# ScalarE normalises all blocks but the first two, POOL none: the opening of a fused attention and feed-forward layer

**Trace summary.** One profiled execution on the slowest core, in us unless ns is written; L12 is line 12 of the kernel. 1 busy time (PEld: TensorE's weight loads), 2 busy tenths in 40 slices (PEclk: granted clock), 3 DMA queues, 4 the chain that ended last, 5 costly groups with the idle time before them and its releaser, 6 DMA issues.

```text
span 444.6 us, 7614 instructions
## 1 busy us (share of the span) xinstructions
PE 395.0 (89%) x2916; PEld 156.4 (35%) x2916; DVE 279.9 (63%) x558; ACT 334.2 (75%) x456; POOL 153.1 (34%) x216
## 2 busy tenths in 40 slices
PE   4799588798889998899988989989899899999995
PEld 3465312332222241122221321211223366566664
DVE  3999685728925419993154589867223585766665
ACT  1165378678988969899969799999998655656561
POOL 4576076960322023402020060110201345555452
PEclk9699769799999999999999999999999999999999
DMA  6500001100100000110000011110000000101011
GB/s 212 114 1 0 2 3 59 38 2 1 47 19 9 26 1 0 49 54 19 25 4 24 25 49 50 46 63 10 25 0 1 26 0 1 48 1 49 1 47 49
DMA packets 15563, 13.37 MB, mean 30 GB/s; under 512 B 6048, under 2 KB 12960, under 8 KB 15520
## 3 DMA queue, kind: packets, MB, share of 16 engines
q1 hardware_dynamic: 14272, 12.20, 8.6%
q10 hardware_dynamic: 1248, 0.59, 0.5%
HBM read 6.50 MB, written 2.10 MB: 19 GB/s over the span
## 4 chain that ended last, share of the span: by engine, by line
PE 39%; ACT 32%; issue 14%; DVE 11%; POOL 2%; DMA 1%; POOLq 0%; DVEq 0%; ACTq 0%
ACT probs L528 31%; PE pp L1099 12%; PE pp L1053 10%; PE pp L1036 5%; PE pp L1115 5%; PE pp L1000 3%; POOL probs L457 1%; DMA x<-in_L_attn_x_dram 1%; DVE stats L576 1%; PE pp L965 1%; ACT stacks L301 1%; PE pp L1082 1%; PE pp L1072 1%; DVE probs L797 1%; PE pp L969 1%
## 5 line engine op out<-in xcount | busy, mean ns | idle before, releaser
L528 ACT ACTIVATE probs<-pp 128x1024 f32<-128x1024 f32 (+3 forms) x320 | 256.9, 968 | 30.4 <-PE pp L1036 30.0
L1053 PE MATMUL pp<-probs,vst 128*32 128x512 f32 (+3 forms) x1280 | 153.0, 550 | 3.2 <-POOL probs L457 2.1
L457 POOL TENSOR_SCALAR_AFFINE_SELECT probs<-probs 128x256 f32<-128x256 f32 x128 | 61.3, 492 | 222.9 <-ACT probs L528 221.1
L1036 PE MATMUL pp<-stacks 64*128 64x512 f16 (+3 forms) x640 | 107.3, 364 | 26.8 <-ACT probs L528 12.7
L1036 PEld LDWEIGHTS pp<-stacks 64*128 64x128 f16 x640 | 26.9, 94 | 163.3 <-ACT probs L528 135.7
L480 POOL TENSOR_TENSOR probs<-probs 128x512 f32<-128x512 f32 x28 | 42.7, 1525 | 35.7 <-ACT probs L549 35.6
L1099 PE MATMUL pp<-xh,qkv 128*128 128x512 f16 x128 | 48.5, 379 | 1.4 <-DVE probs L890 1.4
L1099 PE MATMUL pp<-xl,qkv 128*128 128x512 f16 x128 | 48.5, 379 | 0.0
L540 ACT ACTIVATE probs<-pp 128x512 f32<-128x512 f32 x32 | 19.1, 597 | 30.3 <-PE pp L1099 30.1
L1053 PEld LDWEIGHTS pp<-probs,vst 128*32 128x32 f32 x1280 | 25.7, 108 | 44.0 <-issue 28.6
L890 DVE TENSOR_TENSOR probs<-probs,pp 128x512 f32<-128x512 f32 x32 | 21.9, 685 | 20.3 <-ACT probs L540 17.4
(11 more groups left out here) (147 smaller groups left out, 392.4 us busy)
## 6 DMA issues: line engine op xcount, KB each, us to landing
x<-in_L_attn_x_dram SPq DMA_DIRECT2D x4, 512.0 KB, 9.6
w<-in_L_ffn_w_gate_up_dram SPq DMA_DIRECT2D x8, 256.0 KB, 2.7
ynum<-yraw SPq DMA_DIRECT2D x16, 128.0 KB, 2.7
yden<-yraw SPq DMA_DIRECT2D x16, 128.0 KB, 2.8
out_dram<-x SPq DMA_DIRECT2D x3, 512.0 KB, 3.0
w<-in_L_ffn_w_proj_dram SPq DMA_DIRECT2D x4, 256.0 KB, 3.3
out_dram<-x SPq DMA_DIRECT2D x4, 128.0 KB, 1.8
wqkv<-in_L_attn_Wq_dram ACTq DMA_DIRECT2D x1, 256.0 KB, 8.9
```

Of the source, the lines that this page charges most:

```text
L457: nc.gpsimd.affine_select(out=v, in_=v, compare_op=ALU.is_ge, fill=0.0, base=0, pattern=[[0, 2], [1, BLK]], channel_multiplier=-1).then_in ...
L528: nc.scalar.activation(probs_v[:, n % PRING, 2 * p:2 * p + 2, off:CH], pair(SLOT[("S", n, p)])[:, :, off:CH], ACT.Exp, scale=exp_scale).th ...
L1036: ins = mm(pair(SLOT[u])[:, j, off:CH], kst[rows, i, BLK * s:BLK * (s + 1)], qst[rows, c % 2, RATIO // 2 * i + p, off:CH], start=True, sto ...
L1053: ins = mm(acc(i)[32 * r:32 * r + 32, off:CH], vst[:, s, i, :], probs_v[:, n % PRING, r, off:CH], start=s == 0, stop=n == LASTV[(c, i)])
```

**Old kernel.**

| | us |
|---|---|
| median of 3 runs | 446.93 |
| lowest, highest | 446.34, 448.25 |
| the profiled execution, own time | 446.48 |
| its span in the profile | 444.6 |
| busy in the span: PE | 395.0 |
| ACT | 334.2 |
| DVE | 279.9 |
| POOL | 153.1 |

**Task.**

```python
x = L0_attn_x                                   # 1 x 2048 x 256, float32
xn = _layernorm(x)                              # (x - m) / sqrt(v + 1e-5)
# attention: 16 heads of 16, 4 key/value groups
q, k, v = xn @ Wq + bq, xn @ Wk + bk, xn @ Wv + bv
q_hat = q / (norm(q) + 1e-6); k_hat = k / (norm(k) + 1e-6)
q_r, k_r = rope(q_hat * alpha * sqrt(16)), rope(k_hat)
scores = where(causal, q_r @ k_r^T / sqrt(16), -inf)
attn_out = softmax(scores) @ v @ Wo + bo
# feed-forward: ternary weights in groups of 64
gate, up = xn @ ternary(w_gate_up)^T
ffn_out = rms_norm(silu(gate) * up) @ ternary(w_proj)^T
out = x + attn_out + ffn_out
```

**Modification.** ScalarE normalises blocks 2 to 15, VectorE blocks 0 and 1, POOL none. ScalarE squares the first chunk's rows out of PSUM. VectorE rotates and splits all four blocks of the first chunk; the second chunk's squares move behind the first chunk's turns. The turn of the keys comes last of five units, and VectorE copies it. The projection weights load on SyncE's queue behind the first chunk of x, the rotation tables behind the second; alpha loads first on ScalarE's queue.

```diff
@@ -34,8 +34,8 @@
 WARM = [22, 12]
 BOUND_OK = 40.0
 TURN_AHEAD = [[1], [], [2, 3], [4], [5], [6], [7], []]
-POOL_BLOCKS = [1, 0, 0, 0]
-UNITS = [1, 2, 3, 0, 4]
+ACT_NORMAL = tuple(range(2, NBLK))
+UNITS = [1, 2, 3, 4, 0]
 NT = len(UNITS)
 TURN_IN_0 = {15: 2}
 PAIRS = NBLK // 2
@@ -216,8 +217,6 @@
         v_ready = sem("v_ready")
         bias_in, bias_ready = sem("bias_in"), sem("bias_ready")
         squared = sem("squared")
-        scaled = sem("scaled")
-        pool_split = sem("pool_split")
         stack_ready = sem("stack_ready")
         turned = sem("turned")
         turned_out = sem("turned_out")
@@ -326,23 +325,19 @@
                 [128, b1 - b0, QKH, D]), ALU.mult))
             link(eng.tensor_tensor(mine, mine, heads(rb)[:, b0:b1], ALU.add))
-        def split(eng, link, b0, b1, cast):
-
-            q, k = heads(ra)[:, b0:b1, 0:HEADS], heads(ra)[:, b0:b1, HEADS:QKH]
-            cast(qslot(b0, b1, 0), q)
-            link(cast(kslot(b0, b1, 0), k))
-            eng.tensor_tensor(qslot(b0, b1, 2), q, qslot(b0, b1, 0), ALU.subtract)
-            link(eng.tensor_tensor(kslot(b0, b1, 1), k, kslot(b0, b1, 0), ALU.subtract))
-
         @block.sync
         def _(sp):
             for c in range(NCH):
                 sp.dma_start(x[:, BPC * c:BPC * (c + 1), :], x_v[:, BPC * c:BPC * (c + 1), :]).then_inc(x_in[c], 16)
-            for dst, src, w in ((bo[:, :], bo_d, C), (alpha[:, :], alpha_d, HEADS)):
-                sp.dma_start(dst, src[None, :].broadcast_to([128, w])).then_inc(small_in, 16)
-            sp.dma_start(cost[:, :, :], cos_v).then_inc(small_in, 16)
-            sp.dma_start(sint[:, :, :], sin_v).then_inc(small_in, 16)
+                if c == 0:
+                    sp.dma_start(wqkv[:, :, 0:C], wq_d.rearrange("(a p) n -> p a n", p=128)).then_inc(wqkv_in, 16)
+                    sp.dma_start(wqkv[:, :, C:QK], wk_d.rearrange("(a p) n -> p a n", p=128)).then_inc(wqkv_in, 16)
+                    sp.dma_start(wqkv[:, :, QK:QKV], wv_d.rearrange("(a p) n -> p a n", p=128)).then_inc(wqkv_in, 16)
+                if c == 1:
+                    sp.dma_start(cost[:, :, :], cos_v).then_inc(table_in, 16)
+                    sp.dma_start(sint[:, :, :], sin_v).then_inc(table_in, 16)
+            sp.dma_start(bo[:, :], bo_d[None, :].broadcast_to([128, C])).then_inc(bo_in, 16)
             sp.dma_start(wo[:, :, :], wo_d.rearrange("(t p) n -> p t n", p=128)).then_inc(wo_in, 16)
             def load_weights(k):
@@ -414,13 +409,6 @@
             nc.gpsimd.tensor_tensor(brow[64:96, :], bqkv[64:96, :], brow[64:96, :], ALU.subtract).then_inc(bias_ready, 1)
             pool.wait_ge(bias_ready, 1)
-            for c in range(1, NCH):
-
-                pool.wait_ge(rstd_ready, 2)
-                for b in range(BPC * c, BPC * (c + 1)):
-                    nc.gpsimd.tensor_scalar(xn[:, b, :], x[:, b, :], rstd[:, b:b + 1], nmr[:, b:b + 1],
-                                            ALU.mult, ALU.add).then_inc(xn_ready, 1)
-
             def values(c):
                 pool.wait_ge(qkv_ready, BPC * (c + 1))
@@ -428,24 +416,7 @@
                     vst[:, BPC * c:BPC * (c + 1), :, 0:2 * D:2],
                     qkv_v[:, BPC * c:BPC * (c + 1), QK:QKV].rearrange("p n (g d) -> p n g d", g=GROUPS)).then_inc(v_ready, 1)
-            def rope_block(c):
-
-                b0 = BPC - POOL_BLOCKS[c]
-                n = POOL_BLOCKS[c]
-
-                def cast(dst, src):
-                    one = ones[:, None, None, :].broadcast_to([128, n, src.shape[2], D])
-                    return nc.gpsimd.tensor_tensor(dst, src, one, ALU.mult)
-
-                pool.wait_ge(scaled, c + 1)
-                rotate(nc.gpsimd, link, c, b0, BPC)
-                if c:
-                    pool.wait_ge(turned, NT * c)
-                split(nc.gpsimd, link, b0, BPC, cast)
-                nc.gpsimd.memset(warm[:, :], 0.0).then_inc(pool_split, 1)
-
             values(0)
-            rope_block(0)
             pool.wait_ge(xh_ready, PAIRS)
             for n, (c, i, s) in enumerate(steps):
                 if n in MASKED:
@@ -465,6 +436,7 @@
                                                 ALU.subtract).then_inc(xl_ready, 1)
                 if s == BPC * c + BPC - 1 and i == (0 if c else RATIO - 1):
+                    pool.wait_ge(bo_in, 16)
                     nc.gpsimd.tensor_tensor(x[:, BPC * c:BPC * (c + 1), :], x[:, BPC * c:BPC * (c + 1), :],
                                             bo[:, None, :].broadcast_to([128, BPC, C]), ALU.add).then_inc(xbo_ready, 1)
@@ -483,11 +455,9 @@
         @block.scalar
         def _(act):
+            act.dma_start(alpha[:, :], alpha_d[None, :].broadcast_to([128, HEADS])).then_inc(alpha_in, 16)
             for dst, src, w in ((bqkv[:, 0:C], bq_d, C), (bqkv[:, C:QK], bk_d, KV), (bqkv[:, QK:QKV], bv_d, KV)):
                 act.dma_start(dst, src[None, :].broadcast_to([128, w])).then_inc(bias_in, 16)
-            act.dma_start(wqkv[:, :, 0:C], wq_d.rearrange("(a p) n -> p a n", p=128)).then_inc(wqkv_in, 16)
-            act.dma_start(wqkv[:, :, C:QK], wk_d.rearrange("(a p) n -> p a n", p=128)).then_inc(wqkv_in, 16)
-            act.dma_start(wqkv[:, :, QK:QKV], wv_d.rearrange("(a p) n -> p a n", p=128)).then_inc(wqkv_in, 16)
             act.wait_ge(ones_ready, 1)
@@ -505,12 +475,38 @@
                 act.wait_ge(qkv_psum, b + 1)
                 nc.scalar.copy(qkv_v[:, b, :], src).then_inc(qkv_ready, 1)
+            def normal(b):
+                act.wait_ge(rstd_ready, 1 if b < BPC else 2)
+                nc.scalar.activation(xn[:, b, :], x[:, b, :], ACT.Identity, bias=nmr[:, b:b + 1],
+                                     scale=rstd[:, b:b + 1]).then_inc(xn_act, 1)
+
+            def square(b, src):
+                act.wait_ge(qkv_psum, b + 1)
+                nc.scalar.activation(rb[:, QK * b:QK * (b + 1)], src[:, 0:QK], ACT.Square).then_inc(squared, 1)
+
+            normals = list(ACT_NORMAL)
+
+            def normal_pair():
+                for b in normals[0:2]:
+                    normal(b)
+                del normals[0:2]
+
+            normal_pair()
             x_turned(0, pp[:, 0, :])
             for pb in range(PAIRS):
                 for p in TURN_AHEAD[pb]:
                     x_turned(p, pp[:, p % 2, :])
+                    if pb >= 2:
+                        normal_pair()
                 for b in (2 * pb, 2 * pb + 1):
-                    qkv_rows(b, pp[:, 2 + b % 4, 0:QKV])
+                    src = pp[:, 2 + b % 4, 0:QKV]
+                    if b < BPC:
+                        square(b, src)
+                    qkv_rows(b, src)
+                if pb < 2:
+                    normal_pair()
+                    if pb:
+                        normal_pair()
             act.wait_ge(escale_ready, 1)
             exp_scale = nc.scalar.alloc_register("exp_scale")
             nc.scalar.reg_load(exp_scale, escale[0:1, 0:1].bitcast(i32))
@@ -583,7 +579,7 @@
                 nc.vector.scalar_tensor_tensor(out=nmr[:, b0:b1], in0=mv[:, b0:b1, 0], scalar=-1.0, in1=rstd[:, b0:b1],
                                                op0=ALU.mult, op1=ALU.mult).then_inc(rstd_ready, 1)
-            def guard():
+            def guard_scales():
                 link(nc.vector.scalar_tensor_tensor(out=ash[:, :], in0=alpha[:, :], scalar=-1.0, in1=alpha[:, :],
                                                     op0=ALU.mult, op1=ALU.min))
@@ -599,6 +595,9 @@
                                              float((254 + UNIT) << 23), ALU.mult, ALU.add))
                 nc.vector.tensor_scalar(escale[:, :], escale[:, :], 2.0 ** (-2 * UNIT), None,
                                         ALU.mult).then_inc(escale_ready, 1)
+
+            def guard_shift():
+
                 nc.vector.memset(asc[:, HEADS:QKH], float(2 ** UNIT))
                 nc.vector.tensor_scalar(asc[:, 0:HEADS], alpha[:, :], ainv[:, 0:1], None, ALU.mult)
                 link(nc.vector.tensor_scalar(ash[:, :], ash[:, :], ainv[:, 0:1], None, ALU.mult))
@@ -620,16 +619,8 @@
                 rows = qkv_v[:, BPC * c:BPC * (c + 1), 0:QK]
                 rb_n = rb[:, :].rearrange("p (n c) -> p n c", n=BPC)
                 if c == 0:
-
-                    for b in range(0, BPC, 2):
-                        dve.wait_ge(qkv_ready, b + 2)
-                        ins = nc.vector.tensor_tensor(rb_n[:, b:b + 2], rows[:, b:b + 2], rows[:, b:b + 2], ALU.mult)
-                        ins.then_inc(squared, 1)
-                    for b in range(0, BPC, 2):
-                        dve.wait_ge(squared, b // 2 + 1)
-                        ins = nc.vector.tensor_reduce(n2[:, QKH * b:QKH * (b + 2)], flat(rb)[:, QKH * b:QKH * (b + 2)],
-                                                      AX.X, ALU.add)
-                    link(ins)
+                    dve.wait_ge(squared, BPC)
+                    link(nc.vector.tensor_reduce(n2[:, 0:NH], flat(rb), AX.X, ALU.add))
                 else:
```

(46 more changed lines are left out.)

**Outcome.** Slower: a run takes 0.73% more time than it did.

| | before | after |
|---|---|---|
| median, us | 446.93 (5 runs, 445.56 to 448.25) | 449.35 (5 runs, 448.95 to 451.56) |
| the profiled execution, own time | 446.48 | 449.24 |
| its span | 444.6 | 447.2 |
| busy: PE | 395.0 | 395.4 |
| ACT | 334.2 | 340.7 |

The medians lie 2.4 us (0.54%) apart. The ratio over all the runs is 1.0073, 95% interval 1.0049 to 1.0098: slower, clear of noise. POOL lost 13 us of work, which was no gain; ScalarE took 6.5 us more.

What follows compares the result with a forecast made beforehand. The opening, up to the first score matmul at 54.24 us, was taken as the bound, by its projection chain. +3.1 + 1.0 - 2.2 - 0.5 = +1.4, lowered to +1.2 us: 448.1 us, range 444.9 to 451.3.

Steps and rivals of the forecast that it cites:

- The projections are the later chain, and VectorE's saving is hidden: Opening: projections reach the first score matmul later than VectorE's rotation, so the rotation's saving near 2 us is hidden.
- ScalarE's four squares and six normalisations make TensorE resume 3.1 us later: Opening: 4.1 us of ScalarE work before the releasing copy, partly in gaps; TensorE resumes projecting near 29.0, not 25.95.
- The clock costs perhaps 1.0 us: Opening: TensorE idles most of 24.8 to 29, so the projections after it run slower, perhaps 1.0 us more.
- The hope that part of this loss might not come: Opening: part of the 1.0 us clock loss may not come, or may be regained in the first chunk.
- Turns to scores shrink from 8.2 to 6.0: End of opening: turned blocks no longer wait for VectorE's second-chunk squares, so turns to scores save 2.2 us.
- The keys' copy by VectorE saves 0.5 at the second chunk: Second chunk: VectorE copying the keys saves about 0.5 us more.
- a discount: Whole kernel: the sum of +1.4 us lowered to +1.2, as part of the clock loss may not come or be regained.
- The denser turns: First chunk, in the faster case: denser turns keep the clock up for 1 us more.
- the strongest way to the other side: Opening: normalising fits ScalarE's gaps, clock holds; 1 us lost against 2.7 gained, plus 1 us: 444.2 us; faster 0.18.

**Why the prediction came true, and which of its steps did not.**

**The main cause: shown.** The kernel became 2.4 us slower because ScalarE's new work stands in its queue ahead of the copy that lets TensorE go on projecting: six of its fourteen normalisations and four squares, made between 21.75 and 27.46 us. With the twelve normalisations of blocks 4 to 15 given back to POOL alone, the kernel took 446.36 us instead of 449.35, and the first scores (the first matmul of the attention) began at 51.13 us instead of 56.15. With the squares alone given back to VectorE it took 447.90 us. POOL had nothing else to do there: in the kernel after it stands idle for 9.75 us before its next instruction at 25.78. Where it normalises, the longest wait of TensorE for one of its blocks, in three traces, is 0.46 us; ScalarE's replacement stands on the path. The other parts of the change, left in with POOL normalising, came to no difference that the runs can tell (ratio to before 0.9964 to 1.0008).

**"The projections are the later chain, and VectorE's saving is hidden": right.** VectorE finished its rotation and split at 41.6 us instead of 45.4 and then waited 10.2 us for the first turn. It gained more than the 2 us forecast, and none of it counted.

**"ScalarE's four squares and six normalisations make TensorE resume 3.1 us later": it was 2.2.** The work was forecast at 4.1 us and took 4.3, by two errors that nearly cancel: a normalisation of 256 columns, scaled from copies to 0.40 us, took 0.50 from one start to the next (mean record 0.63 us), and a square, put at 0.43, took 0.33. The Trainium skill, page "Advanced Engine Details and Errata", section "The Read-Write Bubble", says that ScalarE and VectorE expose memory latency between instructions, and that ScalarE is closer to PSUM and VectorE to SBUF. The trace has the operation with fewer columns, from SBUF to SBUF, as the longer one (0.63 us against 0.48 for a copy of 384 columns out of PSUM), but the normalisation also takes a scale and a bias for each partition, and no run separates the two. The forecast missed in what comes off the 4.3 us. ScalarE's idle 0.61 us was filled and its four copies stood closer together, 0.8 us in all where 0.3 was allowed; and the first projections were done 1.33 us earlier, not 0.7, since x arrived 0.5 us sooner and the clock rose sooner.

**"The clock costs perhaps 1.0 us": the mis-sized term.** It cost 2.9 in this trace. TensorE was busy 0.64 us of the three before 28 us, and from 28 to 34 us the granted clock was 0.50. Blocks 4 and 5 and the turn behind them took from 28.13 to 34.53 us, where the kernel before ran the same from 25.95 to 29.41: 6.4 against 3.5 us. With idle transposes in the gap, the two blocks ran at the full pace and the first scores began 2.5 us earlier. The prediction had taken the price from a stretch of sixteen matmuls in which the clock rose halfway, and this one stayed at 1.2 GHz throughout. The hope that part of this loss might not come was wrong; in the opening all of it came. How the loss divides between this term and the one above differs from execution to execution: in the trace of a kernel with the same opening, changed only in the order of turns of the third and fourth chunk, TensorE resumed 3.5 us later than before, the slow stretch cost 1.7, and the turns began at 51.23 us as against 51.19.

**"Turns to scores shrink from 8.2 to 6.0": they shrank to 5.0.** The turns bring the rotated queries and keys into the form that the scores need. The wait for VectorE's second-chunk squares was gone as forecast, and the turns were packed with the clock at 1.00, where the kernel before had 0.87 from 45 to 52 us. At the first scores the forecast sum was +1.9 us and the trace shows +1.91. That is luck: the later resuming was put 0.9 us too high, the clock's cost 1.9 too low, and the saving in the turns 1.0 too low.

**"The keys' copy by VectorE saves 0.5 at the second chunk": right there.** From the last copy of sums of chunk 1 to the first exponential of chunk 2 it is 4.10 us instead of 4.60. What the prediction left out, at a price of nothing and without a reason, is what the same order does later: it puts the keys' turn of 1.07 us last at the later chunks. The lag behind the kernel before grew by 0.35 us at the third chunk and 0.55 us at the fourth, and TensorE's pauses there went from 0.95 and 1.80 to 1.32 and 2.38 us. With the old order, the keys fourth of five, in all chunks the kernel took 448.61 us and the pauses were 1.13 and 1.82; with it in the late chunks alone they were 1.10 and 1.84, but the time, 449.17 us, could not be told from the change. With POOL normalising, the old late order made the first pause 1.03 us instead of 1.34, but the second 2.27 instead of 2.35. So the order's effect on the first pause is seen in every pair of traces, that on the second in two of three, and its effect on the time is likely but not settled.

**The sum.** Forecast: +1.2 us after a discount. Measured: +2.4. The prediction gave 0.50 to a change within 0.5% and 0.32 to a slower kernel than that, and the second came, if narrowly. By the traces, 2.18 (release) + 2.94 (slow clock, up to the turns) - 3.21 (turns to scores) = 1.91, then +0.4 in the first chunk, -0.7 up to the middle of the second, and +0.9 at the two later chunk starts, 2.55 in all. In the first chunk TensorE waited for POOL's masks:

```profile
70.55 0.64 PE L1049 MATMUL pp<-probs,vst 128*32 128x256 f32 x8 [0.83 <-POOL probs L428]
...
72.52 0.43 PE L1049 MATMUL pp<-probs,vst 128*32 128x128 f32 x8 [0.90 <-POOL probs L428]
```

VectorE's second-chunk work, moved behind the first scores, runs at the same time (66.2 to 71.8 us); that the two belong together was not tried. The denser turns did keep the clock up for longer: it is at 0.50 from 58 to 65 us, where before it was from 50 to 64. With these waits in the same chunk, that brought nothing by its end. The measured time lies within the range, and the strongest way to the other side, normalisation that fits ScalarE's gaps with the clock held, did not happen: the gap in front of the release was only 0.61 us.

**Where a gain in the opening went.** Giving the twelve normalisations back to POOL made the opening 5.0 us shorter than the change at the first scores, and filling TensorE's gap with idle transposes 2.5 us; they kept 3.0 and 0.65 us of it. The rest was lost where chunks begin. With POOL normalising, the lead of 5.0 us over the changed kernel was whole at the end of chunk 1, fell by 1.2 us at the second chunk, where the granted clock was 0.50 from 84 to 90 us, and by 1.1 at the fourth, where it was 0.50 from 231 to 237; TensorE's pauses were no longer than in the changed kernel. With the gap filled, the lead of 2.5 us fell by 2.0 at the third chunk and by the rest at the fourth, where the pauses were longer (2.34 and 2.72 us against 1.32 and 2.38) and matmuls ran slow behind both. At each chunk start TensorE's program skips a conditional block. The Trainium skill, page "Runtime: NRT & Kernel Launch", section "Instruction fetch mechanics", says that a taken branch to code outside what is loaded must wait for a transfer. The traces fit this: all sixteen pauses, two in each of eight kernels, end 2.3 to 2.8 us after a transfer of the code queue begins. The pause would then be what TensorE's own work does not cover of that time. In the changed kernel the last matmul ahead of the fourth chunk ends at 232.02 us, just as the transfer begins, and the pause is 2.38 us; in the kernel before, the transfer begins at 229.5 and work lasts until 230.06, and the pause is 1.80. No run took the branch away, so the cause is not shown, nor is what moves the transfer against the work.

**What to carry to other kernels.**

Before moving work to an engine with idle time, look at what in its queue other engines wait for: ScalarE's busy share of 75% said nothing of the few us in front of one copy. If the move opens a gap in TensorE's work, price it with matmuls wholly at the lower clock, not with a stretch in which the clock rises. And check a gain of the opening at fixed events further on: here one kernel kept 3.0 of 5.0 us and another 0.65 of 2.5.

**What the runs showed of the hardware.**

- A gap with 0.64 us of TensorE work in 3 us was followed by 6 us at the lower clock (0.50), with a projection block at 2.9 us instead of 1.56. Filled with idle transposes, the same gap left the clock at 1.00.
- Some of VectorE's small operations are slowed while POOL normalises. The same operation on 128x80 values takes 0.52 us before, with POOL at work, 0.20 us after, and 0.54 us once POOL normalises again. Here are the three in this order:

```profile
29.05 0.52 DVE L641 TENSOR_SCALAR nvy<-n 128x80 f32<-128x80 f32 x1
```

```profile
27.17 0.20 DVE L632 TENSOR_SCALAR nvy<-n 128x80 f32<-128x80 f32 x1
```

```profile
27.42 0.54 DVE L637 TENSOR_SCALAR nvy<-n 128x80 f32<-128x80 f32 x1
```

- TensorE pauses by 0.95 to 2.34 us at the start of the third chunk and 1.80 to 2.72 us at that of the fourth in all eight kernels; the profile puts it down to "issue", to nothing that it shows. Its length alone does not decide on the clock: behind the pause at the fourth chunk matmuls ran slow in six kernels, with pauses from 1.82 us up, and at full pace in two, with pauses of 1.80 and 2.37 us.
